# The cross weights of a recommendation tower loaded by ScalarE's DMA queue instead of the sync engine's

## The chip, the cores and the metric

The kernel runs on one core of a Trainium2 chip. Its engines are TensorE (PE; its weight loads are shown apart as PEld), VectorE (DVE), ScalarE (ACT), GpSimd (POOL) and SyncE (SP), which here only issues transfers. The metric is the device time of one launch in microseconds (us), the median of repeated runs.

## The reference, cut to what matters

For each of 1024 samples, 50 rows of 300 numbers are gathered from tables. Two attention poolings over the 50 rows and a linear layer give `h` (300). All 44,850 products of two different elements of `h`, each scaled by a fixed gate `g`, are multiplied with the matrix `w7`. The result and a linear map of `h` give a 300-vector `out8`, which is multiplied with 200 key rows of the sample. A small network ends it.

```
h = concat([q1, q2]) @ w5 + b5                 # q1, q2: the two attention poolings
iu, ju = triu_indices(300, k=1)
g = (v @ v.T)[iu, ju]
cross = h[:, iu] * h[:, ju] * g                # 44850 products per sample
f7 = cross @ w7 + b7                           # w7: 44850 x 300
out8 = concat([h @ w6 + b6, f7]) @ w8 + b8
z = einsum('bu,bku->bk', out8, label_embedding)   # 200 key rows of 300 per sample
y = relu(relu([z, dense_ctx] @ W_top1 + b1) @ W_top2 + b2) @ W_top3
```

## The kernel before

**Batch tiles and steps.** The samples are 8 batch tiles of 128. The cross products of a tile are 355 "steps" of 128 product rows; in step s TensorE multiplies them with one 128x300 slice of `w7` (`add(s)`, L1278, or L1267 and L1271) and adds to the tile's sum in PSUM. The slices are walked around in a ring, so that several tiles share a slice: tile t joins at step `JOIN[t]` = 0, 125, 225, 318, 387, 503, 596, 685 and leaves 355 steps later. There are 1040 steps in all. One tile is active in steps 0 to 124, two in 125 to 224, then three or four up to 857, two in 858 to 950, one in 951 to 1039. From step 332 to 857 the steps are "split": products and slices are each cut into a high and a low part, and three cheaper matmuls take the place of one full one.

**The loop.** Every engine has its own instruction stream, and each goes through the same loop over s, from -16 to 1092. In iteration s (called loop s below) TensorE spreads features for a later step (16, 10 or 6 steps ahead for one, two or more active tiles; L1243, with L1225 for "left" steps), runs `add(s)`, and runs small units of the tails of tiles; VectorE forms the products of the later step (`products`, L761 and L755), which need that loop's spread; ScalarE evicts `bsel` (L1000) for left steps, makes the high parts (`crossH` L1009, `w7H` L1018), and takes its share of the attention of later tiles. GpSimd makes low parts (`crossL` L629, `w7L` L635) and gathers the rows.

**The attention beside it.** Up to loop 358 each group of 13 to 37 loops carries the attention of one half tile: absolute sums on ScalarE (L846), scores on VectorE (L659), then at the group's first loops a softmax handed to and fro between the two (L854 to L887), the spread weights `pm` (L898, four groups of four in four successive loops), and TensorE's pooling matmuls (L1104, L1107), which wait for `pm`.

**Transfers.** `w7` slices come in pairs of 300 KB, one for two steps, into a ring of `WS` = 4 buffers. Pair n is loaded in loop `PAIR_BEGIN[n] - 6` (`ahead = 2 * WS - 2`); the load waits until the buffer's last user is done: `summed` (TensorE's count of finished steps) at the pair four earlier, or, in split steps, the low part of that pair. Key rows (`le`) come in chunks of five rows (750 KB) into a ring of 5 buffers, from loop 355 on (`first_le`); chunk c waits for `zdone`, VectorE's count of finished chunks, at c - 4. VectorE takes 1.7 to 5 key rows per loop (`key_scores`, L782). Before, both kinds are issued by SyncE, in one stream:

```
while n < len(PAIR_BEGIN) and PAIR_BEGIN[n] <= s + ahead:
    load_w7(n)
    n += 1
...
while c < BT * ZT and s >= first_le and (c < ZR or CHUNK_AT[c - ZR] <= s):
    load_le(c)
    c += 1
```

Who uses a pair: `add` at L1275 waits for `w7_in` in steps that are not split; in split steps ScalarE's `high_weights` (L1018, four loops ahead of the pair) waits for it.

Of the kernel before, what the change touches and what calls it, by code (L numbers as in the profile page):

```python
# [36 lines left out]
KT = GROUPS * TILES_C  # L37
# [22 lines left out]
LA = max(AHEAD.values())  # L60
NS = 4
WS, HS = 4, 3
# [155 lines left out]
for bunch_ in BUNCH:  # L218
# [8 lines left out]
PAIR_BEGIN = [s for s in range(NSTEP) if s % KT % 2 == 0]  # L227
PAIR_END = [min(b + 1, b // KT * KT + KT - 1) for b in PAIR_BEGIN]

SPLIT_PAIRS = [q for q, b in enumerate(PAIR_BEGIN)  # L230
               if b >= FROM and len(active(b)) == len(active(PAIR_END[q])) >= NS - 1]
# [20 lines left out]
def on_pool(r):  # L252

    return r % (4 if len(active(PAIR_BEGIN[SPLIT_PAIRS[r]])) == NS else 2) != 0


def low_counts(r):

    n = sum(on_pool(a) for a in range(r + 1))
    return n, r + 1 - n  # L260
# [106 lines left out]
def build(nc, t_table, t_ids, t_offs, t_le, t_w7, t_vi, t_vj, t_att, t_w5, t_w6, t_w8, t_bias,  # L367
# [6 lines left out]
    with ctx:  # L374
# [158 lines left out]
        def _(sp):  # L533
# [12 lines left out]
            for dst, src in ((bt1[:, :], t_bt1), (bt2[:, :], t_bt2), (wt3[:, :], t_wt3)):  # L546
                sp.dma_start(dst, src).then_inc(const_in, 16)

            def load_w7(n):
                if n >= WS:  # L550
                    if n - WS in SPLIT_PAIRS:
                        r = SPLIT_PAIRS.index(n - WS)
                        if on_pool(r):
                            sp.wait_ge(low_w7_pool, low_counts(r)[0])
                        else:
                            sp.wait_ge(low_w7_dve, low_counts(r)[1])
                    else:
                        sp.wait_ge(summed, PAIR_END[n - WS] + 1)
                kp = PAIR_BEGIN[n] % KT // 2
                sp.dma_start(w7[:, n % WS, :, :].rearrange("p k u -> p (k u)"), t_w7[kp, :, :]  # L560
                             ).then_inc(w7_in[n % WS], 16)

            def load_le(c):
                if c >= ZR:
                    sp.wait_ge(zdone, c - ZR + 1)
# [3 lines left out]
                sp.dma_start(le[:, c % ZR, :, :].rearrange("p k u -> p (k u)"),  # L569
                             t_le[t * P:(t + 1) * P, a * ZK * EMB:(a + 1) * ZK * EMB]).then_inc(le_in[c % ZR], 16)  # L570

            ahead = 2 * WS - 2
            first_le = max(FROM, UNIT_AT["tail", BT - 1, TAIL - 1]) + 20
            n, c = 0, 0
            for s in range(-LA - ahead, LOOPS):
                while n < len(PAIR_BEGIN) and PAIR_BEGIN[n] <= s + ahead:
                    load_w7(n)
                    n += 1
                if s == first_le:
                    sp.wait_ge(unit_ev, UNIT["tail", BT - 1, TAIL - 1] + 1)  # L580
                    sp.dma_start(wt1[:, :, :], t_wt1).then_inc(dense_in, 16)
                    sp.dma_start(wt2[:, :, :], t_wt2).then_inc(dense_in, 16)
                    sp.dma_start(zc[:, :, KEYS:], t_dense.rearrange("(t p) c -> p t c", p=P)).then_inc(dense_in, 16)
# [3 lines that stand above are left out]
                for t in range(BT):  # L587
                    if s == UNIT_AT["top", t, TOP - 1] + 1:
                        sp.wait_ge(unit_ev, UNIT["top", t, TOP - 1] + 1)
                        sp.dma_start(out[:, t * P:(t + 1) * P], yrow[:, t % 2, :]).then_inc(y_out[t % 2], 16)  # L590
# [244 lines left out]
        def _(act):  # L835
# [184 lines left out]
            def f7_rows(t):  # L1020
                act.wait_ge(summed, END[t])
                nc.scalar.activation(h2[:, t, 0:EMB], ps[:, ACC + SLOT[t], 0:EMB], ACT.Copy).then_inc(f7_out, 1)

            act.wait_ge(stage_in, 16)
            nc.scalar.activation(pick[:, :], stage[:, :], ACT.Copy).then_inc(picked, 1)
            act.wait_ge(wv_mm, 1)
# [24 lines left out]
                join_unit(0, j)  # L1051
            act.wait_ge(g_step, 2)

            for s in range(-LA, LOOPS):
                for p in LEFT_AT.get(s, ()):
                    left_rows(p)
                for p in MADE_AT.get(s, ()):
                    if is_split(p):
                        high_part(p)
                for r, m in enumerate(SPLIT_PAIRS):  # L1060
                    if PAIR_BEGIN[m] - 4 == s:
                        high_weights(r)
                if beside(s):
                    n, i, size = beside(s)
                    if 2 <= n - 1 < 2 * BT:
                        if i < SWAPS:
                            swap(n - 1, i)
                        if i == STAGES - 1:
                            exp_weights(n - 1)
                        if WEIGHED <= i < POOL_FROM:  # L1070
                            spread(n - 1, share(PSAM, POOL_FROM - WEIGHED, i - WEIGHED))
                    if 2 <= n - 2 < 2 * BT and i == 0:
                        normalise(n - 2)
                    if n < 2 * BT:
                        absolutes(n, share(XT, size, i))
                        if i == size - 1:
                            exp_scores(n)
                for t in range(1, BT):
                    if HSPLIT_AT[t] == s:
                        high_half(t)  # L1080
                for key in UNITS_OF.get(s, ()):
                    unit(*key)
                for t in range(BT):
                    if END[t] == s:
                        f7_rows(t)
# [303 lines left out]
```

## Time and profile before

| | |
|---|---|
| median of 3 runs | 2015.84 us (2010.8 to 2017.02) |
| profiled execution | 2012.46 us, its span 2010.7 us |
| PE busy | 1763.2 us (88%) |
| DVE busy | 1625.2 us (81%) |
| POOL busy | 1279.7 us (64%) |
| ACT busy | 936.4 us (47%) |
| HBM read | 473.39 MB, 235 GB/s over the span |

Busy time is the time in which an engine executes; waits on semaphores and the issuing of transfers are not in it. Times in the views are counted from the span's start. Loops run through 114 us (step 0) to 1900 us (step 1039); what lies ahead is the attention of the first tile, what lies behind the key rows that are left. "SPq" is SyncE's queue. A releaser in brackets is what ended an idle time.

### The profile page before, as it was taken

How to read it: one execution, taken by the hardware profiler on the slowest of the kernel's cores; microseconds unless marked ns; L12 is line 12 of the kernel's file. 1: busy time of each engine (PE TensorE's matmuls, PEld its weight loads, DVE VectorE, ACT ScalarE, POOL GpSimd, SP SyncE). 2: the span in 40 equal slices, each digit the busy share in tenths (PEclk: the TensorE clock that was granted, in tenths of full speed). 3: DMA queues.
4: the chain of work that ended last, by engine and by line, in shares of the span. 5: the costliest groups of instructions: out<-in, count | busy, mean ns of one | idle time of the engine just before them, and what ended most of it. 6: DMA issues, size and time to landing. Idle time of an engine off the chain costs nothing.

```text
span 2010.7 us, 34873 instructions
## 1 busy us (share of the span) xinstructions
PE 1763.2 (88%) x10375; PEld 1470.1 (73%) x10375; DVE 1625.2 (81%) x6248; ACT 936.4 (47%) x2499; POOL 1279.7 (64%) x1118
## 2 busy tenths in 40 slices
PE   0488899899999999999999999999999999997711
PEld 0264566566666799999999999999999997665411
DVE  5578688787887249994699769958998999998897
ACT  3446556655666355555555545555555651000000
POOL 6755566665663389998799869988998990000000
PEclk9788899999999999999999999999999999999755
DMA  6576666665654248882398648956877888999996
GB/s 185 161 216 202 207 193 196 181 189 152 177 157 119 68 165 278 296 298 81 105 310 294 225 150 292 301 185 226 306 259 261 280 278 324 402 362 351 379 402 250
DMA packets 143783, 475.70 MB, mean 237 GB/s; under 512 B 21926, under 2 KB 22223, under 8 KB 143466
## 3 DMA queue, kind: packets, MB, share of 16 engines
q1 hardware_dynamic: 124394, 412.01, 59.9%
q0 software_dynamic: 19200, 61.47, 11.0%
q8 instruction: 83, 1.36, 0.3%
q14 instruction: 106, 0.87, 0.1%
HBM read 473.39 MB, written 0.00 MB: 235 GB/s over the span
## 4 chain that ended last, share of the span: by engine, by line
PE 70%; DVE 9%; issue 7%; ACT 5%; DMA 4%; POOL 3%; SPq 0%; DVEq 0%; ACTq 0%; POOLq 0%
PE ps L1267 25%; PE ps L1278 15%; PE ps L1271 12%; PE ps L1243 8%; DMA w<-in_w 4%; DVE le L782 3%; PE ps L1107 3%; POOL x L619 2%; DVE full L761 2%; DVE junkv L659 2%; PE ps L1205 2%; PE ps L1135 2%; PE ps L1225 1%; ACT pm L898 1%; ACT junka L846 1%
## 5 line engine op out<-in xcount | busy, mean ns | idle before, releaser
L629 POOL TENSOR_TENSOR crossL<-full,crossH 128x512 fp32r<-128x512 f32 (+1 forms) x520 | 639.5, 1251 | 146.9 <-ACT crossH L1009 135.5
L761 DVE SCALAR_TENSOR_TENSOR full<-ps,gate,wins 128x512 f32<-128x512 f32 (+3 forms) x913 | 493.5, 560 | 235.4 <-PE ps L1243 231.7
L782 DVE SCALAR_TENSOR_TENSOR le<-le,ps 128x300 f32<-128x300 f32 x1600 | 650.5, 456 | 3.6 <-DMA le<-in_le 3.6
L1278 PE MATMUL ps<-w,full 128*128 128x300 f32 x1912 | 573.6, 433 | 33.0 <-DMA w<-in_w 32.1
L1267 PE MATMUL ps<-w7H,crossH 128*128 128x300 f32 x1884 | 536.3, 302 | 1.9 <-POOL w7L L635 1.6
L1267 PE MATMUL ps<-w7L,crossH 128*128 128x300 f32 x1884 | 532.8, 300 | 0.0
L1009 ACT ACTIVATE crossH<-full 128x512 fp32r<-128x512 f32 (+1 forms) x520 | 307.2, 592 | 360.9 <-DVE full L761 293.5
L619 POOL DMA_INDIRECT x<-in_table,idx x400 | 392.5, 981 | 123.3 <-issue 116.1
L1278 PEld LDWEIGHTS ps<-w,full 128*128 128x128 f32 x1912 | 350.7, 195 | 149.6 <-DMA w<-in_w 55.7
L1267 PEld LDWEIGHTS ps<-w7L,crossH 128*128 128x128 f32 x1884 | 355.4, 189 | 13.7
L1267 PEld LDWEIGHTS ps<-w7H,crossH 128*128 128x128 f32 x1884 | 354.3, 188 | 8.5 <-POOL w7L L635 4.1
L1243 PE MATMUL ps<-hT,pick 128*128 128x512 f32 (+3 forms) x1079 | 350.4, 372 | 5.8 <-DVE full L761 5.8
L659 DVE SCALAR_TENSOR_TENSOR junkv<-x,wv 128x300 f32<-128x300 f32 x800 | 330.9, 468 | 22.5 <-DMA x<-in_table,idx 22.1
L1271 PE MATMUL ps<-w7H,crossL 128*128 128x300 f32 x1884 | 344.5, 301 | 0.0
L1271 PEld LDWEIGHTS ps<-w7H,crossL 128*128 128x128 f32 x1884 | 286.1, 188 | 0.0
L635 POOL TENSOR_TENSOR w7L<-w,w7H 128x600 fp32r<-128x600 f32 x172 | 257.3, 1496 | 8.1 <-ACT w7H L1018 8.0
L1243 PEld LDWEIGHTS ps<-hT,pick 128*128 128x128 f32 x1079 | 193.1, 193 | 57.6 <-issue 26.9
L1000 ACT ACTIVATE bsel<-ps 128x512 f32<-128x512 f32 (+3 forms) x161 | 73.3, 455 | 285.5 <-PE ps L1225 253.1
L1018 ACT ACTIVATE w7H<-w 128x600 fp32r<-128x600 f32 x261 | 181.5, 696 | 49.6 <-DMA w<-in_w 48.0
L846 ACT ACTIVATE junka<-x 128x300 f32<-128x300 f32 x400 | 180.0, 450 | 32.2 <-DMA x<-in_table,idx 21.0
L755 DVE SCALAR_TENSOR_TENSOR full<-ps,gate,bsel 128x512 f32<-128x512 f32 (+3 forms) x161 | 92.5, 574 | 57.9 <-PE ps L1243 57.6
L782 DVE DVE_READ_ACCUMULATOR le<-le,ps 128x1 f32 x1600 | 125.5, 78 | 0.0
(100 smaller groups left out, 1011.8 us busy)
## 6 DMA issues: line engine op xcount, KB each, us to landing
le<-in_le SPq DMA_DIRECT2D x320, 750.0 KB, 4.7
w<-in_w SPq DMA_DIRECT2D x521, 300.0 KB, 4.6
x<-in_table,idx POOLq DMA_INDIRECT x400, 3.5
stage<-in_pick SPq DMA_DIRECT2D x1, 1438.0 KB, 6.3
w<-in_w SPq DMA_DIRECT2D x2, 703.1 KB
h<-in_vi SPq DMA_DIRECT2D x1, 710.0 KB, 5.4
h<-in_vj SPq DMA_DIRECT2D x1, 710.0 KB, 7.4
wt<-in_wt SPq DMA_DIRECT2D x1, 512.0 KB
```

Source lines behind the costliest of these rows:

```text
L619: nc.gpsimd.indirect_dma_start(out=x[:, slot, t, 0:EMB], out_offset=None, in_=t_table, in_offset=bass.IndirectOffsetOnAxis(ap=idx[:, slot, ...
L629: nc.gpsimd.tensor_tensor(crossL[:, p % NH, 0:n], full[:, ring(p, 0, len(active(p)))], crossH[:, p % NH, 0:n].bitcast(f32), ALU.subtract). ...
L635: nc.gpsimd.tensor_tensor(w7L[:, r % HS, :, :], w7[:, m % WS, :, :], w7H[:, r % HS, :, :].bitcast(f32), ALU.subtract).then_inc(low_w7_pool, 1)
L659: last = nc.vector.scalar_tensor_tensor(junkv[:, 2 * ((t + slot) % 2) + head, :], x[:, slot, t, 0:EMB], 1.0, wv[:, head, 0:EMB], ALU.mult, ...
L761: last = nc.vector.scalar_tensor_tensor(full[:, ring(p, n, w)].rearrange("p (t b) -> p t b", b=P), ps[:, ABANK + BUNCH_OF[p] % 2, shared(p ...
L782: last = nc.vector.scalar_tensor_tensor(le[:, c % ZR, k % ZK, :], le[:, c % ZR, k % ZK, :], 1.0, ps[:, OUT_BANK[t], 0:EMB], ALU.mult, ALU. ...
L846: nc.scalar.activation(junka[:, :], x[:, slot, t, 0:EMB], ACT.Abs, accum_out=absum[:, t:t + 1]).then_inc(abs_done, 1)
L1009: nc.scalar.activation(crossH[:, p % NH, 0:n], full[:, ring(p, 0, len(active(p)))], ACT.Copy).then_inc(high, 1)
L1243: last = nc.tensor.matmul(ps[:, ABANK + BUNCH_OF[p] % 2, shared(p, n, w)] .rearrange("p (t b) -> p t b", b=P), lhs, hT2[:, at, c, :], star ...
L1267: nc.tensor.matmul(ps[:, ACC + SLOT[t], 0:EMB], crossH[:, s % NH, cols(n, 1)], w, start=False, stop=False)
L1271: last = nc.tensor.matmul(ps[:, ACC + SLOT[t], 0:EMB], crossL[:, s % NH, cols(n, 1)], wh, start=False, stop=(s == END[t] - 1))
L1278: last = nc.tensor.matmul(ps[:, ACC + SLOT[t], 0:EMB], full[:, ring(s, n, 1)], w7[:, m % WS, k, :], start=False, stop=(s == END[t] - 1))
```

## The change

The function `load_w7` and its loop move from SyncE's stream to ScalarE's, with the same waits, the same semaphores and the same distance of six steps. In ScalarE's stream the load stands at the top of loop s, ahead of all that ScalarE does in that loop. SyncE keeps the key rows and the outputs. Before, the first four pairs were issued as soon as SyncE had nothing else to do; now they stand in ScalarE's loops -6, -4, -2 and 0.

```diff
--- before.py
+++ after.py
@@ -546,20 +546,6 @@
             for dst, src in ((bt1[:, :], t_bt1), (bt2[:, :], t_bt2), (wt3[:, :], t_wt3)):
                 sp.dma_start(dst, src).then_inc(const_in, 16)
 
-            def load_w7(n):
-                if n >= WS:
-                    if n - WS in SPLIT_PAIRS:
-                        r = SPLIT_PAIRS.index(n - WS)
-                        if on_pool(r):
-                            sp.wait_ge(low_w7_pool, low_counts(r)[0])
-                        else:
-                            sp.wait_ge(low_w7_dve, low_counts(r)[1])
-                    else:
-                        sp.wait_ge(summed, PAIR_END[n - WS] + 1)
-                kp = PAIR_BEGIN[n] % KT // 2
-                sp.dma_start(w7[:, n % WS, :, :].rearrange("p k u -> p (k u)"), t_w7[kp, :, :]
-                             ).then_inc(w7_in[n % WS], 16)
-
             def load_le(c):
                 if c >= ZR:
                     sp.wait_ge(zdone, c - ZR + 1)
@@ -569,13 +555,9 @@
                 sp.dma_start(le[:, c % ZR, :, :].rearrange("p k u -> p (k u)"),
                              t_le[t * P:(t + 1) * P, a * ZK * EMB:(a + 1) * ZK * EMB]).then_inc(le_in[c % ZR], 16)
 
-            ahead = 2 * WS - 2
             first_le = max(FROM, UNIT_AT["tail", BT - 1, TAIL - 1]) + 20
-            n, c = 0, 0
-            for s in range(-LA - ahead, LOOPS):
-                while n < len(PAIR_BEGIN) and PAIR_BEGIN[n] <= s + ahead:
-                    load_w7(n)
-                    n += 1
+            c = 0
+            for s in range(-LA, LOOPS):
                 if s == first_le:
                     sp.wait_ge(unit_ev, UNIT["tail", BT - 1, TAIL - 1] + 1)
                     sp.dma_start(wt1[:, :, :], t_wt1).then_inc(dense_in, 16)
@@ -1021,6 +1003,20 @@
                 act.wait_ge(summed, END[t])
                 nc.scalar.activation(h2[:, t, 0:EMB], ps[:, ACC + SLOT[t], 0:EMB], ACT.Copy).then_inc(f7_out, 1)
 
+            def load_w7(n):
+                if n >= WS:
+                    if n - WS in SPLIT_PAIRS:
+                        r = SPLIT_PAIRS.index(n - WS)
+                        if on_pool(r):
+                            act.wait_ge(low_w7_pool, low_counts(r)[0])
+                        else:
+                            act.wait_ge(low_w7_dve, low_counts(r)[1])
+                    else:
+                        act.wait_ge(summed, PAIR_END[n - WS] + 1)
+                kp = PAIR_BEGIN[n] % KT // 2
+                act.dma_start(w7[:, n % WS, :, :].rearrange("p k u -> p (k u)"), t_w7[kp, :, :]
+                             ).then_inc(w7_in[n % WS], 16)
+
             act.wait_ge(stage_in, 16)
             nc.scalar.activation(pick[:, :], stage[:, :], ACT.Copy).then_inc(picked, 1)
             act.wait_ge(wv_mm, 1)
@@ -1051,7 +1047,12 @@
                 join_unit(0, j)
             act.wait_ge(g_step, 2)
 
+            ahead = 2 * WS - 2
+            loaded = 0
             for s in range(-LA, LOOPS):
+                while loaded < len(PAIR_BEGIN) and PAIR_BEGIN[loaded] <= s + ahead:
+                    load_w7(loaded)
+                    loaded += 1
                 for p in LEFT_AT.get(s, ()):
                     left_rows(p)
                 for p in MADE_AT.get(s, ()):
```

**ScalarE, loops 35 to 38**, in the attention of half tile 2: the end of its softmax and the spreading of `pm`. Before:

```order
L887 ACTIVATE ew<-es,neg_lone 128x1
L885 ACTIVATE ew<-es,negmax 128x6 x4
L887 ACTIVATE ew<-es,neg_lone 128x1
L898 ACTIVATE pm<-ew,sel 128x48 [waits pooled,ew_done]
L898 ACTIVATE pm<-ew,sel 128x48 x3
L846 ACTIVATE junka,absum<-x 128x300 [waits abs_done]
L898 ACTIVATE pm<-ew,sel 128x48 x4
L846 ACTIVATE junka,absum<-x 128x300 [waits abs_done]
L898 ACTIVATE pm<-ew,sel 128x48 x8
L846 ACTIVATE junka,absum<-x 128x300 [waits abs_done]
```

After (the same instructions have other line numbers: L885 is now L867, L887 is L869, L898 is L880, L846 is L828):

```order
L869 ACTIVATE ew<-es,neg_lone 128x1
L1017 DMA w_64<-in_w 128x600 [waits summed]
L880 ACTIVATE pm<-ew,sel 128x48 [waits pooled,ew_done]
L880 ACTIVATE pm<-ew,sel 128x48 x3
L828 ACTIVATE junka,absum<-x 128x300 [waits abs_done]
L880 ACTIVATE pm<-ew,sel 128x48 x4
L828 ACTIVATE junka,absum<-x 128x300 [waits abs_done]
L1017 DMA w_64<-in_w 128x600 [waits summed]
L880 ACTIVATE pm<-ew,sel 128x48 x8
L828 ACTIVATE junka,absum<-x 128x300 [waits abs_done]
L1017 DMA w_64<-in_w 128x600 [waits summed]
```

The load for step 42 now stands ahead of the first group of `pm`, and that for step 44 between the second and the third.

**SyncE, near the end of the loop**, where one tile is active. Before:

```order
L560 DMA w_64<-in_w 128x600 [waits summed] x2
L569 DMA le<-in_le 128x1500 [waits zdone]
L560 DMA w_64<-in_w 128x600 [waits summed]
L569 DMA le<-in_le 128x1500 [waits zdone]
L590 DMA out_y<-yrow 1x128 [waits unit_ev]
L560 DMA w_64<-in_w 128x600 [waits summed] x2
L569 DMA le<-in_le 128x1500 [waits zdone]
```

After, from the same region to the last key row:

```order
L555 DMA le<-in_le 128x1500 [waits zdone] x40
L572 DMA out_y<-yrow 1x128 [waits unit_ev]
L555 DMA le<-in_le 128x1500 [waits zdone] x43
L572 DMA out_y<-yrow 1x128 [waits unit_ev]
L555 DMA le<-in_le 128x1500 [waits zdone] x30
```

The `w7` loads are gone from between the key rows, and what is left waits for VectorE's chunks and for the outputs alone.

## Rows read from the trace of the kernel before

**Rows 1.** busy us of each engine in three stretches (columns in the first line)

```profile
core 0: us, PE busy (x) PEld busy (x) DVE busy (x) ACT busy (x) POOL busy (x), PEclk, DMA share, GB/s
...
640.00:1655.00 1015.00, 1007.58 (x6803) 959.13 (x6801) 821.72 (x2595) 539.29 (x973) 875.06 (x687) 1.00 0.70 230
...
1812.00:1905.00 93.00, 67.47 (x236) 44.69 (x236) 76.83 (x370) 3.76 (x13) 0.00 (x0) 0.83 0.95 361
1905.00:1985.00 80.00, 11.22 (x43) 8.38 (x41) 80.00 (x415) 2.42 (x8) 0.00 (x0) 0.52 1.00 402
```

**Rows 2.** page, DMA issues: tiles, count, KB each, us to landing

```profile
w<-in_w SPq DMA_DIRECT2D x521, 300.0 KB, 4.6
```

**Rows 3.** waits of SyncE's queue: us in total, times, longest

```profile
SPq L569 <- DVE le L782: 794.8, 311, 10.9
```

**Rows 4.** chain that ended last, 1812 to 1905, by line

```profile
by line: DMA w<-in_w 49.7%; PE ps L1278 18.6%; DVE le L782 10.8%; DVE full L761 5.0%; issue 4.8%; PE ps L1243 3.0%; PE ps L1183 1.5%; SPq L569 1.4%; PE ps L1185 1.1%; PE ps L1129 0.9%; DVE full L755 0.9%; PE ps L1199 0.6%; ACT qT L964 0.5%;
```

**Rows 5.** waits of DVE in 1812 to 1905: us, times, longest

```profile
DVE full L755 <- PE ps L1243: 7.9, 4, 3.7
DVE full L761 <- PE ps L1243: 7.2, 6, 4.1
DVE le L782 <- DMA le<-in_le: 3.6, 4, 2.2
```

**Rows 6.** L560 in 110 to 215: ns min/median/max, and landing

```profile
L560 SPq DMA_DIRECT2D w<-in_w x50: 327/328/328, 117.0 to 213.2; - x50
...
DMA to landing us min/median/max: 2.7/4.2/6.1
```

**Rows 7.** L1278 in 110 to 215: what ended its idle time

```profile
  DMA w<-in_w: 8.4, 13
```

**Rows 8.** page, absolute sums: busy us, mean ns, idle before

```profile
L846 ACT ACTIVATE junka<-x 128x300 f32<-128x300 f32 x400 | 180.0, 450 | 32.2 <-DMA x<-in_table,idx 21.0
```

**Rows 9.** timeline 139 to 162, PE: start us, duration us, line, tiles

```profile
152.93 1.31 PE L1278 MATMUL ps<-w,full 128*128 128x300 f32 x2
158.08 1.37 PE L1104 MATMUL ps<-x,pm 128*128 128x301 f32 x2 [3.84 <-ACT pm L898]
```

**Rows 10.** timeline 139 to 162, ACT

```profile
145.44 0.52 ACT L854 ACTIVATE es<-score,wv 128x25 f32<-128x25 f32 x2 [4.57 <-DVE junkv L659]
...
153.23 1.08 ACT L898 ACTIVATE pm<-ew,sel 128x48 f32<-128x48 f32 x4
...
156.01 2.02 ACT L898 ACTIVATE pm<-ew,sel 128x48 f32<-128x48 f32 x8
```

**Rows 11.** timeline 182 to 200, PE, then ACT

```profile
190.27 1.23 PE L1278 MATMUL ps<-w,full 128*128 128x300 f32 x4
195.56 1.37 PE L1104 MATMUL ps<-x,pm 128*128 128x301 f32 x2 [4.07 <-ACT pm L898]
...
192.12 1.07 ACT L898 ACTIVATE pm<-ew,sel 128x48 f32<-128x48 f32 x4
```

**Rows 12.** waits of PE in 215 to 640

```profile
PE ps L1104 <- ACT pm L898: 6.6, 3, 3.6
```

**Rows 13.** timeline 1633 to 1643, SyncE's queue, ACT, POOL

```profile
1633.46 0.43 SPq L560 DMA_DIRECT2D w<-in_w  x1
...
1634.43 0.51 ACT L1009 ACTIVATE crossH<-full 128x384 fp32r<-128x384 f32 x1
...
1639.16 0.71 ACT L1018 ACTIVATE w7H<-w 128x600 fp32r<-128x600 f32 x1 [0.72 <-DMA w<-in_w]
...
1641.39 1.51 POOL L635 TENSOR_TENSOR w7L<-w,w7H 128x600 fp32r<-128x600 f32 x1
```

**Rows 14.** landing of L560's loads: 640 to 760, 1560 to 1660, 1812 to 1905

```profile
DMA to landing us min/median/max: 2.7/2.8/12.3
...
DMA to landing us min/median/max: 4.6/4.9/6.3
...
DMA to landing us min/median/max: 4.2/6.1/8.4
```

## The prediction

> **What bounds the kernel now.** I read the busy times of the stretches first. From 640 to 1655 us TensorE is busy 1007.58 of 1015 us [rows 1]: it sets the pace there by itself, and no transfer can give anything back. From 1905 to 1985 us VectorE is busy 80.00 of 80 us with key rows, and the transfers run at 402 GB/s with all 16 engines busy (share 1.00) [rows 1]. In between, from 1812 to 1905 us, nobody is full: PE 67.47 and DVE 76.83 of 93 us, transfers at 361 GB/s [rows 1]. The chain of waits shows why: 49.7% of that stretch is "DMA w<-in_w", the landing of w7 pairs [rows 4]. It is a ring of waits. SyncE waits for VectorE's chunk before it issues a key load (794.8 us in all, 311 times) [rows 3], the w7 load stands behind it, TensorE waits for that, and VectorE waits for TensorE's spread (7.9 + 7.2 us) or for key rows (3.6 us) [rows 5]. Since VectorE has no gap afterwards, only VectorE's idle time in this stretch can shorten the end.
>
> The other place is the start. From 110 to 215 us one tile is active, a step is short, and the landing of a pair (median 4.2 us [rows 6]) is about what six steps take: 13 waits for w, 8.4 us [rows 7]. Up to 640 us nothing of the le traffic is there, and SyncE has nothing to do but the w7 loads, so there they go out the moment TensorE frees a buffer.
>
> **The change, part by part.**
>
> *The issue itself.* 521 loads [rows 2] are issued by ScalarE. A SyncE issue takes 0.33 us [rows 6]; no row shows one on ScalarE. Bounds: nothing, where ScalarE waits anyway, and 0.33 us each where its next instruction is on the path. I take 0.33 us at the places below and nothing elsewhere (from 640 to 1655 us ScalarE is busy 539 of 1015 us [rows 1]).
>
> *Half tile 2, a loss.* In loops 31 to 40 ScalarE runs far behind TensorE: it waits for VectorE's scores until 145.44, then goes through the softmax [rows 10]. TensorE has meanwhile added step 44 at 152.93, and then waits 3.84 us for `pm`, until 158.08 [rows 9]. As the order shows, the load for step 44 will stand behind the second group of `pm`: the third group starts at 156.01 [rows 10]. With two issues ahead that cost something (for 42 and 44) it is issued by 156.7 and lands 4.2 us later [rows 6], at 160.9. Step 44 takes 1.31 us [rows 9]: 162.2, and only then may TensorE do the pooling that it did at 158.08. Loss 162.2 - 158.1 = 4.1 us. Queued behind TensorE is the spread of loop 48, for which VectorE waits next, so the loss stays.
>
> *Half tile 3.* The same in loops 68 to 80: the second group of `pm` starts at 192.12, and the load for step 80 will stand ahead of it. 192.12 + 2 x 0.33 + 4.2 = 197.0. Steps 80 and 81 take 1.23 us, pooling then starts at 198.2 instead of 195.56 [rows 11]: 2.6 us.
>
> *Later half tiles.* Two or more tiles are active, a step is longer, and a late load hides behind the wait for `pm`. What is left is that two issues per softmax push `pm` back, for which TensorE waited three times from 215 to 640 us (6.6 us in all) [rows 12]: 3 x 2 x 0.33 = 2.0 us.
>
> *Short steps at the start.* The 13 waits of [rows 7] are of loads that arrive just in time; ScalarE may be within an absolute sum when TensorE frees the buffer. One takes 0.45 us [rows 8]; half of one, 0.22 us, is my estimate for each: 13 x 0.22 = 2.9 us.
>
> *The first four pairs* are loaded late instead of very early. From loop -16 to 0 ScalarE has little else to do than a few evictions, and TensorE has spreads for 16 steps to make before step 0; with landings of 2.7 to 6.1 us [rows 6] I take 0, at worst half a landing, 2 us.
>
> Sum of the losses up to 640 us: 4.1 + 2.6 + 2.0 + 2.9 = 11.6 us.
>
> *The split steps.* For one pair with three tiles active: SyncE issued at 1633.46; ScalarE comes to the same loop after the high part that starts at 1634.43, so at 1634.94, 1.5 us later. It converts that pair at 1639.16, and GpSimd starts its low part at 1641.39 [rows 13]. The load may land until 1641.39 - 0.71 = 1640.7, that is 5.4 us after 1634.94 + 0.33. The median landing there is 4.9 us now [rows 14]. So 0, with 0.5 us of room.
>
> *One tile again, 1812 to 1905 us, the gain.* Two things go: the load no longer waits for VectorE's chunk ahead of it in the stream, and its packets no longer stand behind a 750 KB key load in the same queue. Landing is 2.8 us where no key load is about, 4.9 us with them, and 6.1 us in this stretch [rows 14]. With a queue of its own I expect about 4. Then VectorE, or the transfers, bound the stretch. The idle time of VectorE is 93 - 76.8 = 16.2 us. The bytes give less: 361 GB/s is 90% of the 402 GB/s that the next stretch shows [rows 1], and the work needs the same bytes. 93 x (1 - 361/402) = 9.5 us. I take 9.5.
>
> Here two rules of the Trainium skill pull apart. Its page "DMA: Bandwidth & Descriptors", section "Issuing engines are not separate DMA queues", says that transfers run on the same 16 engines whoever issues them, and that issuing from several saves the issue time alone; by that there is nearly nothing to gain, and the case is the first rival below. Section "Queues, rings and completion order" says that each engine takes turns between the queues that have work, packet by packet; by that the w7 packets pass the key rows. Before, both kinds stand in one queue, so no row here can decide between the two.
>
> **Sum.** +11.6 - 9.5 = +2.1 us. The profiled execution took 2012.46 us; 2014.6. The median of the runs shown, 2015.84, is 3.4 us above it: 2018.0. By 0.3% (about 6 us, what a measurement of this kernel tells from no change) that is no change.
>
> **The rivals.**
>
> *A. The forecast:* losses and gain about even, 2012 to 2022 us. Chance 0.38.
>
> *B. Slower: the tail gives nothing back.* The mechanism: from 1812 us on the 16 engines are 95% busy [rows 1], a w7 pair takes its share of full engines from whichever queue, and lands after 6 us as now. For it speaks that share; against it that 4.9 us are seen at lower load where a key load stands ahead, and 2.8 us where none does [rows 14]. It decides if the median landing in the tail stays above 5.5 us. What is left is the earlier issue, 1 to 3 us on some loads, together perhaps 2 us: 2018 + 7.5 = 2025.5. Chance 0.30.
>
> *C. Faster: the tail gives all of VectorE's idle time back, the start loses less.* The place is the stretch from 1812 to 1905 us, where the waits of [rows 5] are 18.7 us; the 402 GB/s would not be a ceiling. With landing at 3.5 us in the start, and the issues hidden in ScalarE's waits, the first losses shrink to 7. 7 - 18.7 = -11.7 us: 2004. From 4 us more gain than I take it is a case of its own. Chance 0.25.
>
> *D. Slower: ScalarE becomes late in the split steps.* If loads land over 5.4 us after their issue, `w7L` comes late, and as its buffer is in a ring each late pair delays TensorE. The 58 pairs of the last stretch with three tiles, at 0.5 us: +29 us, 2047. Against it the room worked out above. Chance 0.07.
>
> Faster by over 0.3%: C and a little of A, 0.28. Within 0.3%: 0.37. Slower: B, D and a little of A, 0.35. The range of A alone is 2012 to 2022; that for 8 in 10 has to take in B and C: 2003 to 2031.
>
> **What would show it.** In the new profile: (1) TensorE's pooling L1104 of half tiles 2 and 3, now at 158 and 195.6 us, comes 3 to 5 and 6 to 8 us later, and waits for w show up ahead of it at steps 38 to 44; (2) 640 to 1655 becomes no longer, PE stays over 99% busy; (3) the landing of w7 pairs in the tail falls to 4 to 5 us, w leaves the chain there, and VectorE's idle time falls by half or more, with transfers at 400 GB/s; (4) the stretch from step 0 to 640 us is 10 to 13 us longer. The prediction is wrong if (3) fails (B), if w7 issues cost ScalarE more than 0.33 us each, or if TensorE's lateness at the start is made good later by engines that were waiting for something else.

## The result, and the profile after

| | before | after |
|---|---|---|
| median of 12 runs each | 2011.87 us | 2001.82 us |
| ratio, 95% interval | | 0.9936, 0.9915 to 0.9958 |
| profiled execution, its span | 2012.46 us, 2010.7 us | 2000.38 us, 1998.6 us |

The change is faster by 0.6%, some 13 us. The ratio is not that of the two medians, which is 0.9950 or 10 us; the means, 2013.7 and 2001.3 us, give 0.9938. The median lies 16 us below the forecast of 2018 and just outside the range (2003 to 2031). Some 4 of these 16 us are the base: the forecast was built on 2015.84 us from three runs of the kernel before, and twelve runs gave 2011.87. Rival C's 2004 is near by luck: C had 7 us lost in the start and 18.7 gained in the tail, and neither happened.

First the stretches of the new profile, as in [rows 1], with the start added (columns as there):

```profile
110.00:215.00 105.00, 94.09 (x448) 62.65 (x447) 93.30 (x442) 59.80 (x241) 59.61 (x63) 0.91 0.79 249
640.00:1655.00 1015.00, 1007.30 (x6810) 961.85 (x6809) 827.62 (x2594) 536.66 (x972) 881.32 (x692) 1.00 0.69 232
1812.00:1905.00 93.00, 60.23 (x203) 38.14 (x203) 82.38 (x404) 2.85 (x9) 0.00 (x0) 0.81 1.00 391
1905.00:1985.00 80.00, 8.69 (x38) 7.47 (x38) 80.00 (x415) 2.42 (x8) 0.00 (x0) 0.52 0.94 376
```

TensorE still bounds the middle (1007.30 of 1015 us). In the tail the transfers went from 361 to 391 GB/s, their share from 0.95 to 1.00, and VectorE's idle time from 16.2 to 10.6 us. The changed kernel is 6.8 us ahead at the end of step 857, so a window at a fixed time holds somewhat later work than before; the stages further down are free of that.

The chain that ended last in 1812 to 1905 us of the changed kernel, by line, which answers to [rows 4]:

```profile
by line: DMA w<-in_w 56.5%; PE ps L1279 25.2%; issue 13.8%; PE ps L1244 3.8%; PE ps L1186 3.2%; PE ps L1184 1.5%; PE ps L1130 0.9%; ACT qT L946 0.5%; ACT h L1004 0.5%; PE ps L1226 0.3%
```

VectorE's waits in that stretch, which answer to [rows 5]:

```profile
DVE full L743 <- PE ps L1244: 8.6, 7, 2.2
DVE full L737 <- PE ps L1244: 1.4, 1, 1.4
DVE le L764 <- DMA le<-in_le: 0.6, 1, 0.6
```

And the landing of the `w7` loads, now line L1017 on ScalarE's queue, in 1560 to 1660 and in 1812 to 1905 us (us min/median/max; [rows 14] before):

```profile
DMA to landing us min/median/max: 2.9/3.4/4.6
...
DMA to landing us min/median/max: 5.8/7.2/9.4
```

This is the surprise. Landing fell in the split steps (4.9 to 3.4 us), where the forecast had no use for it, and *rose* in the tail (6.1 to 7.2 us), where it was to fall to 4. The second profiles agree: 6.4 us in e0, the kernel before again, and 7.1 in e11, the change again. `w7` is still the largest piece of the chain. And yet the tail is shorter: the loads leave earlier. SyncE's queue waits for key chunks longer than ever, but no `w7` load is behind it any more ([rows 3] before; us in total, times, longest):

```profile
SPq L555 <- DVE le L764: 1129.2, 314, 84.7
```

**Where the time went, stage by stage.** I count TensorE's product matmuls in program order through each trace, take the end of the last one of a step, and subtract. The last stage runs to the end of the span. "Held w7L" are the instructions of VectorE that write `w7L` (89 in each execution) and took over 3 us; more on them below. The table has the profiled executions of all kernels of this study but e7, ordered by what they do in the tail.

```
us                       start-0  0-124  124-332  332-857  857-end  held w7L
w7 behind key loads in SyncE's stream, in the tail
before                    115.3   139.3   438.2    973.5    344.3      0
e0 before again           115.1   134.6   438.3    976.5    341.5      2
e1 ScalarE early only     114.9   135.0   436.6    979.1    343.2      2
e5 ScalarE split only     115.3   138.2   438.3    971.0    340.9      0
e9 le later, split only   115.4   134.3   436.6    982.6    343.1      4
w7 on ScalarE in the tail
the change                113.2   134.3   438.6    973.5    339.0      1
e11 the change again      113.3   134.3   436.6    974.9    333.8      2
e2 ScalarE from loop 355  115.8   138.9   438.2    978.2    337.5      3
e4 ScalarE tail only      115.4   138.9   438.3    977.0    332.5      1
e6 change, le later       115.6   134.2   438.5    988.3    337.6      5
e10 two more issues       115.5   135.6   444.8    979.5    337.0      3
one queue, key loads later in the stream
e3 le two loops later     118.8   140.0   438.1    978.1    335.2      2
e8 the same, tail only    115.8   139.4   433.8    975.6    335.2      1
five w7 buffers
e12 on ScalarE            114.7   138.6   438.4    980.0    333.2      3
e13 on SyncE              114.9   138.9   435.7    975.7    332.9      2
```

One execution differs from the next of the same kernel by several us, so the means of groups are to be read, not single lines. The tail is VectorE's, as the prediction said: from the end of step 857 it is busy for 303.4 to 304.8 us in every one of these executions, and idle for 36.5 to 40.4 us in the first group, 28.0 to 34.5 us in all others.

### The profile page after: what moved, and what is told of

It reads as the page before. It is cut to its first block, busy times and chain, and to the rows that moved or that the text cites. A ratio compares the mean times of both kernels' runs of the same rounds, so it can differ in the third digit from the quotient of the medians.

```text
span 1998.6 us, 34873 instructions
## 1 busy us (share of the span) xinstructions
PE 1757.0 (88%) x10375; PEld 1466.9 (73%) x10375; DVE 1630.4 (82%) x6248; ACT 932.6 (47%) x2499; POOL 1279.2 (64%) x1118
## 3 DMA queue, kind: packets, MB, share of 16 engines
q10 hardware_dynamic: 75024, 160.08, 24.9%
## 4 chain that ended last, share of the span: by engine, by line
PE 67%; DVE 12%; issue 8%; ACT 5%; DMA 4%; POOL 3%; SPq 0%; ACTq 0%; DVEq 0%; POOLq 0%
PE ps L1268 22%; PE ps L1279 17%; PE ps L1272 11%; PE ps L1244 8%; DVE le L764 5%; DMA w<-in_w 4%; DVE full L743 3%; PE ps L1108 3%; POOL x L601 2%; DVE junkv L641 2%; PE ps L1206 2%; PE ps L1136 1%; PE ps L1226 1%; ACT pm L880 1%; ACT junka L828 1%
## 5 line engine op out<-in xcount | busy, mean ns | idle before, releaser
L1279 PE MATMUL ps<-w,full 128*128 128x300 f32 x1912 | 571.3, 432 | 36.5 <-DMA w<-in_w 35.9
L828 ACT ACTIVATE junka<-x 128x300 f32<-128x300 f32 x400 | 180.1, 450 | 111.8 <-PE ps L1279 80.2
L1000 ACT ACTIVATE w7H<-w 128x600 fp32r<-128x600 f32 x261 | 180.7, 692 | 23.2 <-DMA w<-in_w 20.2
```

The lines of the kernel that those rows point to most:

```text
L828: nc.scalar.activation(junka[:, :], x[:, slot, t, 0:EMB], ACT.Abs, accum_out=absum[:, t:t + 1]).then_inc(abs_done, 1)
L1279: last = nc.tensor.matmul(ps[:, ACC + SLOT[t], 0:EMB], full[:, ring(s, n, 1)], w7[:, m % WS, k, :], start=False, stop=(s == END[t] - 1))
```

## The experiments

**e0, the kernel before again.** No edit.

> The kernel before, unchanged, for a second profile of it and as a measure of what two identical kernels differ by. Ratio to before 1.000, interval within 0.3%. Theory S (the 5 us that the first profile of the change gained between steps 0 and 124 are an accident of TensorE's granted clock, which fell in the stretch 226 to 234 us before and not after): this second profile of the same kernel has step 124 at a time that differs from the first by several us, anywhere between the two. Rival (the change itself speeds up the start): step 124 stands within 1 us of where the first profile of before has it, 7 us later than in that of the change.

Ratio 0.9998, 0.9978 to 1.0018. Step 124 stood 4.9 us earlier than in the first profile, with the same code, as theory S has it: the 5 us that the first pair of profiles showed in the start can come about without the change. How often they do is another question, taken up below.

**e1 and e2, early and late apart.** Both streams have the loop of loads; a condition gives each pair to one (`first_le` is 355). In e1, SyncE's stream has the first line below and ScalarE's the second; in e2 they are exchanged.

```diff
+                    if PAIR_BEGIN[n] >= first_le + ahead:
                         load_w7(n)
...
+                    if PAIR_BEGIN[loaded] < first_le + ahead:
                         load_w7(loaded)
```

> ScalarE's queue carries w7 only up to loop 354; from the first key row on SyncE issues w7 again between the key rows, as before. Theory Q (all the gain is where key rows and w7 share a queue, from loop 355 on): ratio 1.000, 2012 us. Theory of the prediction (the start loses): 1.006, 2023 us. Theory of a faster start: 0.997, 2005 us. By Q the stretch from step 857 to the end is as long as before (334 us by the first profile) and the landing of w7 in the tail is 6 us.

> The mirror: SyncE issues w7 up to loop 354, ScalarE from there on. Theory Q: the whole gain is kept, ratio 0.9935, 1999 us. The prediction's theory of a loss in the start: still better than the change, 0.988. Theory of a faster start by the change: 0.9965, half of the gain is gone.

e1: 0.9997 (0.9974 to 1.0021). e2: 0.9938 (0.9912 to 0.9963). The loss of 11.6 us in the start isn't there: e1, which has the change's start alone, gained 0.6 us, and its interval goes from 5 us gained to 4 us lost. The gain comes with the key rows. e1's tail took 343.2 us, with a median landing of 6.4 us from 1812 to 1905 us.

**e3, one queue, key loads two loops later in the stream.** SyncE issues everything, as before.

```diff
-                while c < BT * ZT and s >= first_le and (c < ZR or CHUNK_AT[c - ZR] <= s):
+                while c < BT * ZT and s >= first_le and (c < ZR or CHUNK_AT[c - ZR] + (2 if s < END[-1] - 7 else 0) <= s):
```

> The kernel before, w7 and key rows both on SyncE in one queue, but each key chunk stands two loops later in the stream, so that SyncE seldom has to wait for VectorE's chunk while a w7 load stands behind it. This tells the two halves of the gain apart. If the wait in front of the w7 issue is what cost (issue 1.96 us after the buffer is free with two tiles in the tail, 0.04 us after the change): most of the gain, ratio 0.994 to 0.996, and the issue delay falls to 0.1 us. If it is the queue (packets of w7 behind a 750 KB key load): no gain, 0.999 to 1.003, since landing stays. Later key loads could also starve VectorE in the tail: then over 1.003, with waits of VectorE for le.

0.9929 (0.9900 to 0.9958): all of the gain without a second queue. SyncE's waits for VectorE's chunks, with `w7` behind them, fell from 794.8 us [rows 3] to this:

```profile
SPq L569 <- DVE le L782: 696.4, 285, 8.5
```

The median landing in 1812 to 1905 us stayed long here too, 6.5 us. What changed is when a load leaves. I take the issue of each pair minus the end of TensorE's last matmul on the pair four earlier; the median of the 47 pairs with two tiles is 1.96 us before, 0.04 us after the change, and 0.03 us in e3. Over the 40 pairs behind them, with one tile, it is 0.72, 0.04 and 0.03 us. So in the tail it was the wait in front of the issue, and not the packets in the queue.

**e4 and e5, tail and split steps apart** (ScalarE from loop 858 on; from 355 to 857), by conditions as in e1.

> ScalarE issues w7 only from loop 858 on (two tiles and one), SyncE before that. Between steps 857 and the end the three profiles with SyncE's issues took 344.3, 341.5 and 343.2 us, the two with ScalarE's 339.0 and 337.4: 5 us less, while the medians differ by 12 us. Theory T (all of the gain is in the tail, and profiles of single executions are off by a few us either way): ratio 0.994. Rival T2 (half of it is earlier, in the split steps, where key rows also hold up w7): 0.9975, 2010 us.

> The complement within the key rows' time: ScalarE issues w7 from loop 355 to 857, SyncE before and in the tail. Theory T: ratio 1.000, the tail takes 343 us again. Rival T2: 0.9965.

e4: 0.9980 (0.9957 to 1.0003). e5: 0.9991 (0.9976 to 1.0005). Neither is the whole, and their sum, 6 us, is half of it. Theory T, all in the tail, fell: its 0.994 lies outside e4's interval. T2's 0.9975 fits e4, but its 0.9965 lies outside e5's: no such half is in the split steps.

**e6, both cures together**: the change with e3's edit.

> The change, and each key chunk two loops later in SyncE's stream as well. If the two cure the same thing (SyncE waiting for VectorE's chunk with a w7 load behind it), they don't add: ratio 0.993, as each alone. If the separate queue or the later key loads have a worth of their own, 0.988 to 0.990. If later key loads only starve VectorE once w7 no longer waits: 0.996 to 1.000, with waits of VectorE for le over 5 us in the tail.

0.9940 (0.9915 to 0.9964). They don't add; they cure the same thing.

**e7, every pair by two transfers of 64 partitions.**

```diff
+                for h in range(2):
+                    act.dma_start(w7[64 * h:64 * h + 64, n % WS, :, :].rearrange("p k u -> p (k u)"),
+                                  t_w7[kp, 64 * h:64 * h + 64, :]).then_inc(w7_in[n % WS], 16)
```

> The change with every w7 pair loaded by two transfers of 64 partitions: the same bytes and rows, twice the issues on ScalarE (521 more of 0.33 us, 174 us). If an issue holds up ScalarE's work, as the prediction took it (0.33 us each where ScalarE is needed), the start loses 4 to 8 us and the split steps become tight: ratio to before 0.998 to 1.005. If the issues run beside ScalarE's work, as the trace suggests (a load that stands behind two groups of ew in the program is issued before they start): as the change, 0.993 to 0.995.

1.0627 (1.0590 to 1.0665): 2138.83 us, far outside both expectations. ScalarE's issues from 1050 to 1200 us took not 334 ns each but this (ns min/median/max):

```profile
L1018 ACTq DMA_DIRECT2D w<-in_w x73: 472/611/1607, 1050.0 to 1195.0; - x73
```

and in 640 to 1655 us `w7H` waited for `w` 196.4 us (20.2 in the change). It is no clean measure of an issue, because two things grew at once: the issues of a pair, from 0.33 us to some 1.2, and the time of its packets. `w7`'s queue moved the same 160 MB in 28.0% of the 16 engines' time over 2126.8 us, where the change took 24.9% of 1998.6 us. Which of the two costs the 137 us, and why either grew, these runs don't tell.

**e8 and e9, e3's edit in the tail only, and ahead of it only.**

> The kernel before (one queue, SyncE issues both), key chunks two loops later in the stream only from loop 858 on. Tail-only by ScalarE's queue gave 0.998, the whole gave 0.9936. Theory T2 (the tail is worth some 6 us, as the stage times of the profiles say: 343 us from step 857 to the end with SyncE's mixed stream, 337 with the others; the rest of the 12 us is scatter of the medians or of single slow VectorE instructions): 0.997. Theory T (all in the tail, the 0.998 was a low draw): 0.994.

> The complement: two loops later only ahead of loop 858. T2: 0.999 to 1.000. If the split steps carry a real half of the gain: 0.9965.

e8: 0.9961 (0.9945 to 0.9978), 8 us. e9: 0.9987 (0.9965 to 1.0009), 3 us. With e4 and e5 the tail is worth 4 to 8 us and the split steps 2 to 3.

**e10, two more issues behind each load**, 32 bytes each.

```diff
+                for h in range(2):
+                    slot = (2 * n + h) % 8
+                    if n >= 4:
+                        act.wait_ge(more_in[slot], n // 4 * 16)
+                    act.dma_start(extra[:, 8 * slot:8 * slot + 8], t_ident[0:1, 0:8]).then_inc(more_in[slot], 16)
```

> The change with two more transfers of 32 bytes issued by ScalarE behind every w7 load (1042 more issues, 32 bytes each, nobody waits for them but their own slot four pairs later). It adds the issue and nearly no bytes. If an issue costs ScalarE's work 0.33 us: 344 us more, in the start on the path behind softmax (two softmaxes by 6 to 10 issues, 2 to 3 us each) and in the split steps, where w7H and crossH come 0.7 us later each: ratio to before 1.00 to 1.02. If issues run beside ScalarE's instructions: as the change, 0.993 to 0.995.

0.9997 (0.9980 to 1.0013): between the two expectations. 1042 more issues cost some 13 us against the change, 12 ns each, and 7 us of it lie in steps 124 to 332 (444.8 against 438.6 and 436.6). So an issue isn't free; it is cheap while it is alone. Timeline of ScalarE in e10 (start us, duration us; ACTq are its issues):

```profile
148.13 0.36 ACTq L1019 DMA_DIRECT2D w<-in_w  x1
148.21 0.21 ACT L852 ACTIVATE mxo<-mx 64x8 f32<-64x8 f32 x1
148.44 0.45 ACT L830 ACTIVATE junka<-x 128x300 f32<-128x300 f32 x1
148.53 0.29 ACTq L1025 DMA_DIRECT2D extra<-in_ident  x1
148.80 0.19 ACT L830 ACTIVATION_READ_ACCUMULATOR junka<-x 128x1 f32 x1
148.85 0.26 ACTq L1025 DMA_DIRECT2D extra<-in_ident  x1
149.16 0.86 ACT L857 ACTIVATE mxo<-mx 32x8 f32<-32x8 f32 x4 [0.18 <-issue]
```

The first issue begins and ends while other instructions execute; the third is over at 149.11, and L857 behind it starts 0.18 us after the engine fell idle. ScalarE's waits from 215 to 640 us in e10 show the same at `pm`, for which TensorE waits: 11 times, by at most 0.6 us, two issues:

```profile
ACT pm L882 <- DMA extra<-in_ident: 6.0, 11, 0.6
```

Part of the 13 us may be the waits on the slots and not the issues; that wasn't separated.

**e11, the change again**, beside the halves on the same chip.

> The change once more, beside the two halves on the same chip, with a second profile. Ratio 0.994 (it was 0.9936). Tail from step 857 to the end 337 to 339 us. Theory P (single w7L instructions of VectorE that are held for 4 to 5 us while GpSimd works without a pause are what makes executions of one kernel differ, 2.5 us of TensorE's time each; 0 to 5 of them were in each of nine profiles): the time from step 124 to 857 is 1409 us plus 2.5 us for each such instruction in this profile.

0.9931 (0.9906 to 0.9956). The tail took 333.8 us, below what was expected. Steps 124 to 857 took 1411.5 us, where theory P said 1409 + 2 x 2.5 = 1414.

**e12 and e13, five `w7` buffers**, on the change and on the kernel before: `WS` from 4 to 5, and with it `ahead` from 6 to 8.

> The change with five w7 buffers in place of four, and so eight steps ahead. Theory K (in the start TensorE waits in one piece for softmax when its loads are early, 2.97 us before the 12 matmuls of the qT unit near 228 us, and its clock has then fallen to half: 6.2 us for them in six of eight executions with SyncE's early loads, 3.30 us in all of the five with ScalarE's, where the wait is split up by late loads): with loads early again on ScalarE too, the unit takes 6.2 us in most executions and the start keeps only what the earlier loads themselves give; ratio to before 0.990 to 0.995. The tail is already full of transfers (391 GB/s from 1812 to 1905 us), so it gains at most 3 us: 333 to 336 us from step 857 to the end. Rival: five buffers end the waits for w in the tail (25 us of TensorE) and give 8 us or more: below 0.989.

> The kernel before with five w7 buffers, both kinds of load on SyncE. The pairs stand two loops further ahead of the key chunks in the stream. Theory Q in its sharper form (what costs in the kernel before is that a w7 load is issued 2 us late behind a wait for VectorE's chunk, with six steps to cover it): two steps more cover it, ratio 0.993 to 0.995 without any second queue, tail 335 to 338 us. Rival (a deeper ring only makes w7 wait longer in the same line): 0.999.

e12: 0.9950 (0.9926 to 0.9975). e13: 0.9956 (0.9934 to 0.9979). The rival of e12, below 0.989, and that of e13, no gain, fell. Two more steps of cover cure the tail on one queue as well: 332.9 us, less than was expected, though its loads still leave 3.1 us after their buffer is free (the same median as above, with the pair five earlier). No kernel here is clearly better than the change; e3, which only shifts the key loads, is as good.

## Why the prediction was wrong

**The step that failed is the sum of the losses up to 640 us: +11.6 us forecast, none found.** The profiles show some 3.5 us gained there, and e1, whose loads are the change's up to loop 354, ran in 0.9997 of the time before. Sign (4), 10 to 13 us more from step 0 to 640 us, failed with it: step 332 ends 6.7 us earlier in the profile of the change. The parts of the sum:

*Half tile 2, 4.1 us: nothing.* TensorE in the changed kernel, the same place as [rows 9] (idle before in brackets):

```profile
145.65 2.06 PE L1279 MATMUL ps<-w,full 128*128 128x300 f32 x4 [3.19 <-DMA w<-in_w]
...
151.44 0.77 PE L1279 MATMUL ps<-w,full 128*128 128x300 f32 x2 [1.25 <-DMA w<-in_w]
...
155.00 0.77 PE L1279 MATMUL ps<-w,full 128*128 128x300 f32 x2 [1.77 <-DMA w<-in_w]
155.61 0.70 PE L1105 MATMUL ps<-x,pm 128*128 128x301 f32 x2
```

The waits for `w` came, as sign (1) said, 6.2 us in three. But the pooling L1105 started at 155.61, 2.5 us *earlier* than before, just as all around it. Three numbers were off. ScalarE there:

```profile
148.66 0.33 ACTq L1017 DMA_DIRECT2D w<-in_w  x1
148.83 0.68 ACT L867 ACTIVATE ew<-es,negmax 128x6 f32<-128x6 f32 x3
149.41 0.28 ACT L869 ACTIVATE ew<-es,neg_lone 128x1 f32<-128x1 f32 x1
149.59 0.88 ACT L867 ACTIVATE ew<-es,negmax 128x6 f32<-128x6 f32 x4
150.38 0.28 ACT L869 ACTIVATE ew<-es,neg_lone 128x1 f32<-128x1 f32 x1
150.69 1.09 ACT L880 ACTIVATE pm<-ew,sel 128x48 f32<-128x48 f32 x4
...
152.22 0.33 ACTq L1017 DMA_DIRECT2D w<-in_w  x1
...
153.71 1.78 ACT L880 ACTIVATE pm<-ew,sel 128x48 f32<-128x48 f32 x7
```

The load of 148.66 stands *behind* both groups of `ew` in the program, and left 2 us before the second one was over. The prediction took ScalarE for one line in which an issue waits for the activations ahead of it and holds up those behind. The trace shows the issue done early, while activations ahead of it are still to run. The Trainium skill agrees ("Perfetto Trace Analysis", section "DVE / Act Engine Instruction"): the sequencer pushes an instruction into a wait queue and goes on to the next. So the load for step 44 left at 152.22, where the forecast, moved by the same 2.5 us, has 154.2. And it landed within 2.9 us (the median from 137 to 158 us, longest 3.1), not the 4.2 us of the whole stretch: while TensorE waits, little else is transferred (42 GB/s from 150 to 162 us before). 152.2 + 2.9 = 155.1, and `pm` was ready at 153.71 + 1.78 = 155.5. The third number is the step itself: it was priced at 1.31 us from a row at the lower clock, and took 0.6 (155.00 to 155.61). 2.0 us of issue, 1.3 of landing and 0.7 of the step are 4.0 of the 4.1 us.

*Half tile 3, 2.6 us: nothing,* for the same reason: pooling at 192.86, 195.56 before.

*The pushed `pm`, 2.0 us: nothing,* since a single issue runs beside: TensorE's waits for `pm` from 215 to 640 us are 6.7 us, and were 6.6 [rows 12]. *Just-in-time loads, 2.9 us:* TensorE's waits for w from 110 to 215 us did grow, from 2.8 to 10.6 us (the row of its matmuls alone), but in place of the 7.9 us of waiting for `pm`, which went altogether. They were no addition. The 13 waits of [rows 7] also count matmuls and weight loads together; 5 of them, 2.8 us, are of matmuls.

*And a gain in the profiles that the prediction didn't have: TensorE's clock.* From the end of step 0 to that of step 110 the executions take 108.6 to 110.1 us (e10: 111.5). From there to step 115 they take 16.3 to 16.5 us or 12.6 and less, and in these steps stands a unit of 12 matmuls (L1135) that waits for `qT`, ScalarE's copy of the transposed pooling result `q`. Before the change, then in the changed kernel, in e12 and in e0:

```profile
228.40 6.27 PE L1135 MATMUL ps<-w,qT 101*128 101x300 f32 x12 [2.97 <-ACT qT L917]
```

```profile
223.83 3.30 PE L1136 MATMUL ps<-w,qT 101*128 101x300 f32 x12 [1.31 <-ACT qT L899]
```

```profile
227.01 6.29 PE L1136 MATMUL ps<-w,qT 101*128 101x300 f32 x12 [3.00 <-ACT qT L899]
```

```profile
227.53 3.30 PE L1135 MATMUL ps<-w,qT 101*128 101x300 f32 x12 [3.22 <-ACT qT L917]
```

The granted clock around it, before (226 to 234.5 us), after (222 to 229), in e12 (225 to 234) and in e0 (226 to 231); it is the third number from the end:

```profile
226.00:234.50 8.50, 6.10 (x12) 4.21 (x13) 2.89 (x15) 6.06 (x28) 3.73 (x4) 0.60 0.51 160
```

```profile
222.00:229.00 7.00, 4.83 (x19) 3.00 (x17) 2.70 (x13) 7.00 (x32) 4.12 (x5) 1.00 0.64 164
```

```profile
225.00:234.00 9.00, 6.99 (x16) 4.78 (x16) 2.64 (x13) 6.32 (x29) 3.75 (x4) 0.62 0.44 118
```

```profile
226.00:231.00 5.00, 3.47 (x14) 2.65 (x15) 2.70 (x13) 5.00 (x24) 2.79 (x3) 1.00 0.61 202
```

At the lower level, 1.2 GHz, the 12 matmuls take 6.2 us, at 2.4 GHz 3.30. The length of the wait doesn't decide: e0 ran them in 3.30 us behind 3.22 us of waiting. In the changed kernel the clock had already fallen once, some 6 us ahead of the unit, after the wait for `q`. The matmuls between the two waits then ran at the lower level (217.3 to 222.5 us; before, 221.9 to 225.4):

```profile
217.30:222.50 5.20, 5.13 (x17) 3.56 (x17) 3.86 (x21) 4.38 (x21) 3.98 (x5) 0.67 0.80 235
...
218.85 1.31 PE L1279 MATMUL ps<-w,full 128*128 128x300 f32 x2
```

```profile
221.90:225.40 3.50, 3.46 (x17) 2.39 (x17) 2.94 (x18) 2.76 (x12) 2.78 (x3) 1.00 0.79 237
...
222.85 0.72 PE L1278 MATMUL ps<-w,full 128*128 128x300 f32 x2
```

That cost nothing, because TensorE would have waited for `qT` anyway: the unit starts 6.46 us after the first matmul behind the wait for `q` in both (217.37 to 223.83; 221.94 to 228.40), and the wait in front of it is shorter by what the slow matmuls took. Then the clock was full again for the unit. So the low stretch fell into a wait in the one and onto the path in the other. With four buffers and SyncE's early loads it fell onto the unit in six of eight executions; with ScalarE's in none of five. e12 was made to test whether the lateness of the loads has to do with it: its loads, ScalarE's too, are early again, and the 3.00 us of waiting and the 6.29 us came back. By what way late loads move the low stretch, these traces don't show. Steps 0 to 124 take 134.5 us on ScalarE's loads (mean of e1, e6, e11 and the change) and 138.0 us on SyncE's (mean of eight): 3.5 us gained.

**The tail: right in place for the larger part, wrong in mechanism, 6.8 us instead of 9.5.** Mean of 857-end over the five kernels with `w7` behind the key loads 342.6 us, over the seven that cure it with four buffers (e10 left out) 335.8. Of these 6.8 us 2.3 lie in steps 858 to 950, with two tiles (129.0 us against 126.7 on the mean of the same groups), ahead of the stretch that the prediction priced. The forecast put it down to a queue of its own and a landing of 4 us; sign (3) failed in each part. It was the issue that was late: e3 shows it, with one queue, a landing of 6.5 us and the whole gain. The engines were near their limit in either kernel (shares 0.95 and 1.00), and the loads, which left earlier, took 1.1 us longer to land. Of the two rules weighed in the prediction, "Issuing engines are not separate DMA queues" (Trainium skill, "DMA: Bandwidth & Descriptors") describes the tail: 6.1 us before, 7.2 after. That of turns between queues ("Queues, rings and completion order", on the same page of the Trainium skill) fits the split steps: the median landing from 1300 to 1655 us went from 4.8 to 3.6 us at a share of 0.77, and stayed at 4.7 in e3, where the queue is one. Rival B, built on the former, still failed: it priced the earlier issue at 2 us in all.

**The split steps: 0 forecast, about 2 gained.** Taking 3 us off for each held `w7L` (below), 332-857 is 972.7 us on the mean of before, e0, e1, e4 and e8, and 970.6 on that of e2, e5, e6, e11 and the change. It agrees with e5 and e9 (1.8 and 2.6 us), each of which alone can't be told from nothing. The scatter within either group is about as large, so the 2 us are likely and not shown. Rival D (ScalarE late) didn't come, and sign (2) held: 640 to 1655 us is as full of TensorE's work as before (1007.30 and 1007.58 us).

**The sum:** 3.5 + 2.1 + 6.8 = 12.4 us, where the ratios 0.9936 and 0.9931 say 13 to 14. It closes less well than it looks. e2 and e3 keep SyncE's early loads, and so should lack the 3.5 us, yet gained 12.5 and 14 us; e1, which should show them, gained 0.6. Each lies within its interval of 5 us or so either way, so the 3.5 us stand in the profiles alone. The first stage (113.2 and 113.3 us in the two profiles of the change, 114.7 and more elsewhere) may hold 2 us more, but e6 has the change's early loads and 115.6. What stays open: that, how late loads move the low clock, and the cost of 64 partitions in e7.

## What to carry to other kernels

In a stream of issues that wait, ask of each load not how fast it lands but what wait stands in front of it; putting the key loads, which wait, two loops later in the stream did as much as a second queue. A wait that ends in another wait costs nothing: before pricing a load as late, see what the engine does next, take the landing time of that very moment, and remember that a second engine's issues may run ahead of its work. And a low clock costs nothing where the engine would wait anyway: look at what stands behind the slow matmuls before counting it.

## What the runs showed of the hardware

**Subtractions of VectorE that end with GpSimd's run.** Executions of one kernel spread over 15 us and more. Most of VectorE's 89 `w7L` instructions take 1.2 us, but in each execution none to five take 4 to 5.1 us. In e6, VectorE's w7L over the run (ns min/median/max), and GpSimd during one such:

```profile
L752 DVE TENSOR_TENSOR w7L<-w,w7H x89: 767/1165/4611, 679.4 to 1672.8; 128x600 fp32r<-128x600 f32 x89
...
1135.87 4.51 DVE L752 TENSOR_TENSOR w7L<-w,w7H 128x600 fp32r<-128x600 f32 x1
```

```profile
1133.23 5.10 POOL L611 TENSOR_TENSOR crossL<-full,crossH 128x512 fp32r<-128x512 f32 x4
1138.22 1.51 POOL L617 TENSOR_TENSOR w7L<-w,w7H 128x600 fp32r<-128x600 f32 x1
```

```profile
1140.43 0.40 PE L1268 MATMUL ps<-w7H,crossH 128*128 128x300 f32 x1 [2.44 <-DVE w7L L752]
```

GpSimd worked without a pause up to 1139.7 us; VectorE's subtraction began at 1135.87, in the middle of that run, ended 0.6 us after it, and TensorE waited 2.44 us. All 31 long ones in the executions of the table end so, 0.64 us (0.638 to 0.646) after an unbroken run of GpSimd. But some 70 to 75 of the 89 in each execution also begin while GpSimd works and are not held, as in the kernel before this 1.14 us, wholly inside GpSimd's run:

```profile
1571.66 1.14 DVE L770 TENSOR_TENSOR w7L<-w,w7H 128x600 fp32r<-128x600 f32 x1
```

```profile
1570.17 4.49 POOL L629 TENSOR_TENSOR crossL<-full,crossH 128x384 fp32r<-128x384 f32 x4
```

So what decides whether one is held stays open. Over the table the means of 332-857 for 0, 1, 2, 3, 4 and 5 such instructions are 972.3, 975.4, 976.9, 979.2, 982.6 and 988.3 us: about 3 us each. The Trainium skill ("SBUF — State Buffer", section "SBUF: two separate sides") says that a VectorE instruction with two inputs in SBUF and a GpSimd one that reads SBUF share a port pair, which whichever starts first holds for its whole instruction while the other is blocked. The long ones agree in that VectorE is blocked, but for several of GpSimd's instructions on end, not for one; the short ones, which pass, don't agree. That the port is the cause wasn't tested.

**Issues.** A `w7` issue takes 334 ns on ScalarE (median of the changed kernel, longest 737). On SyncE it takes 327 to 328 in the start [rows 6], but over the whole run before 430 (median, longest 1450). One at a time ScalarE's hide under activations that are already queued; three in a row don't.
